# Relational passes that sum feature-major into 96 nodes per eight tiles, with the second layer's products made block by block inside the first pass

## Chip, cores and metric

One Trainium2 chip, one core. The metric is the device time of one execution in microseconds (us), the median of the runs. Engines are named as in the profile: PE is TensorE, DVE is VectorE, ACT is ScalarE, POOL is GpSimd, and SP is the engine whose queue issues most of the transfers.

## What is computed

A stack of four graph layers on 6250 nodes with 128 features and 106250 edges (src, dst, and one of 8 relations each), the edges sorted by dst. The change concerns the second, a relational layer of two hops on h, the normalised features:

```python
def _rgcn_layer(h, src, dst, et, W, root_w, b, N):
    xw = jnp.einsum('ni,rio->rno', h, W)
    cnt = jnp.zeros((W.shape[0], N), h.dtype).at[et, dst].add(1.0)
    msg = xw[et, src] / cnt[et, dst][:, None]
    agg = jax.ops.segment_sum(msg, dst, num_segments=N)
    return agg + h @ root_w + b
...
for l in range(hop):
    W = jnp.einsum('rb,bio->rio', comp[l], bases[l])
    h = _rgcn_layer(out, src, dst, et, W, root[l], bias[l], N)
    h = jnp.maximum(h, 0.0) if l < hop - 1 else h
    out = SELF_WEIGHT * out + (1.0 - SELF_WEIGHT) * h
```

SELF_WEIGHT is 0.5, and there are two hops. The self loops have relation 8, so each node also takes its own features through W[8]; the kernel adds that matrix to root.

## The kernel before

Nodes are padded to 50 blocks of 128 (`NB`; 49 hold nodes), edges to 832 tiles of 128 (`TILES`), four tiles to a group (`GT`, 208 groups). X, H, A and O are SBUF arrays of 128 partitions by 6400 columns; the node is the partition, and block b has columns 128 b on.

The program has seven stages: preparation (edges turned, repeats counted, adjacency scattered by POOL), normalisation and two dense layers by adjacency, normalisation and the two relational hops, normalisation and a dense layer, normalisation and a layer of anchors with its own pass of 832 gathers. The engines run programs of their own that meet at semaphores; each goes in the order in which it is written, and no scheduler moves anything.

A hop has two parts. **The product loop** (`block_loop` with `hop(l)` L1141 on PE, `evacuate` L824 on ACT and L1851 on DVE): each of 50 blocks of H is staged, turned by PE, copied out by ACT, and multiplied with the eight matrices of the layer in two products of 512 columns. DVE and ACT copy one half each to one of four buffers `xw_out`, and `store_xw` (SP, L549) stores 512 KB to `xw_table`, a row for each relation and node.

**The pass** (`gather_pass` L603 on POOL, `stage_pass` L674 on ACT, `sum_pass` L977 on PE and L1438 on DVE) starts when all 50 stores have landed (L650). POOL gathers each tile's 128 rows of `xw_table` by an indirect transfer; group g goes to buffer g % 4, when ACT has copied its indices to `stage`, which ACT does when the group four back is summed. DVE makes a window for each tile, 128 edges by 256 nodes (two blocks from the group's first on), with the edge's weight where edge and node meet. PE multiplies: the window is the stationary side and the gathered rows move, in two halves, so that the sums come out with the node as partition:

```python
for h in range(2):
    for j in range(GT):
        last = nc.tensor.matmul(bank[g % 2][:, h * P:(h + 1) * P],
                                S3[g % 2][:, j, h * P:(h + 1) * P], G3[g][:, j, :],
                                start=(j == 0), stop=(j == GT - 1))
```

DVE adds the 256 columns to A at the block. A is cleared ahead of each pass (L1448), and O ahead of the second (L1880). Beside the pass, once per round of four groups, ACT, PE and DVE work on one block's own part: turn, multiply with root, add.

Behind pass 1 stand a test for a fallback pass (`if_rest`, `rest_pass`; not taken with these inputs), two DVE operations over all 6400 columns (L1886, L1887), which give the new H, then the second product loop. Behind pass 2 stand the test, one such operation on X (L1890), and `layer_norm`.

Of the kernel before, what the change touches and what calls it, by code (L numbers as in the profile page):

```python
# [6 lines left out]
I32 = mybir.dt.int32  # L7
# [17 lines left out]
LOOK = GROUPS + 1  # L25
# [27 lines left out]
def gnn_stack(nc, x, src, dst, edge_type, Wl1, bl1, Wr1, gamma0, beta0, Wl2, bl2, Wr2,  # L53
# [3 lines left out]
    with ctx:  # L57
# [11 lines left out]
        xw_table = dram("xw_table", [R * NPAD, P])  # L69
# [32 lines left out]
        dl = sb("dl", COLS)  # L102
        wt = sb("wt", COLS)
# [23 lines left out]
        S3 = [S[:, i * GT * 2 * P:(i + 1) * GT * 2 * P].rearrange("p (j d) -> p j d", d=2 * P) for i in range(2)]  # L127
        dst_b = [tail[:, i * GT * P:(i + 1) * GT * P].bitcast(I32) for i in range(2)]
# [17 lines left out]
        rows = sb("rows", 9 * P)  # L146
        BL1, GA0, BE0, BL2, B10, B11, B2, GA2, BE2 = (rows[:, i * P:(i + 1) * P] for i in range(9))
# [4 lines left out]
        own_in, own_T = tail[:, 1024:1024 + P], tail[:, 1024 + P:1024 + 2 * P]  # L152
# [34 lines left out]
        flag1 = H[:, 5 * COLS:5 * COLS + 16]  # L187
        base_s = [tail[:, l * 4 * P:(l + 1) * 4 * P].rearrange("p (n o) -> p n o", n=4) for l in range(2)]
# [51 lines left out]
        repeats_summed = sem("repeats_summed")  # L240
# [36 lines left out]
        adj_free = sem("adj_free")  # L277
# [13 lines left out]
        rows_done = sem("rows_done")  # L291
        residual = sem("residual")
        centred = sem("centred")
        squared = sem("squared")
        mixed = sem("mixed")
# [17 lines left out]
        own_staged = sem("own_staged")  # L313
        own_transposed = sem("own_transposed")
        own_copied = sem("own_copied")
        own_multiplied = sem("own_multiplied")
        own_added = sem("own_added")
# [50 lines left out]
        HOP1, HOP2, PROJ, ANCHOR = range(4)  # L368
        BY_DVE, BY_ACT = (PROJ,), (HOP1, HOP2, ANCHOR)
# [4 lines left out]
        steps_before = lambda i, of=range(4): sum(steps_of(l) for l in of if l < i)  # L374
        NORM_ACT_STEPS = (NB - NORM_DVE) // 5
        stores_at = lambda place: (NB - place + 3) // 4
        blocks_of = lambda g: 4 if not isinstance(g, int) or g < DENSE - 1 else 1
# [54 lines left out]
        def _(sp):  # L432
# [31 lines left out]
            for a, arr in enumerate((src, dst, edge_type)):  # L464
# [15 lines left out]
                (BL1, bl1), (GA0, gamma0), (BE0, beta0), (BL2, bl2), (B10, bias1[0, :]), (B11, bias1[1, :]),  # L480
                (B2, b2), (GA2, gamma2), (BE2, beta2), (ab[:, 0:A5], attn_b), (ab[:, A5:], edge_b))]
            loads += [(b1c[:, :], b1.rearrange("(p o) -> p o", o=1))]
# [9 lines left out]
            def load_adjacency(q, groups):  # L492

                for g in groups:
# [4 lines left out]
                    if q == TO_GIN and g == 0:  # L499
                        sp.wait_ge(adj_free, 1)  # L500
# [56 lines left out]
            for l in range(2):  # L557
# [4 lines left out]
                for b in range(NB // 4 * 4, NB):  # L562
                    store_xw(l, b, b * P, b % 4)
# [1475 lines left out]
```

## Time and profile before

| | us |
|---|---|
| median of 3 runs | 5803.4 (5802.76 to 5804.81) |
| the profiled execution | 5803.5, of which the span is 5801.6 |
| first product loop | 1762.0 to 1863.5 |
| pass 1, first to last gather | 1863.5 to 2908.2 |
| between the passes | 2908.2 to 3030.7 |
| pass 2 | 3030.7 to 4080.7 |

The rows come from one profiled execution, times counted from the start of its span. A group of rows for a line gives how many instructions ran, their busy time and the mean of one; "idle before" is what the engine waited ahead of them, and the arrow names who ended the wait. "issue" means that nothing in the profile ended it.

### The profile page before, as it was taken

To read this page: it belongs to the slowest core of one execution; us is meant where nothing else is said; L and a number is where in the kernel's file an instruction comes from. 1 tells how busy PE (TensorE), PEld (TensorE's weight loads), DVE (VectorE), ACT (ScalarE), POOL (GpSimd) and SP (SyncE) were. 2 spreads that over 40 slices of the span, in tenths; PEclk is the share of its full clock that TensorE was granted. 3 is DMA by queue.
4 is the path that set the end of the run, shared out by engine and by line. 5 is a ranking of instruction groups with operands and counts; after the bars stand their busy time and mean duration, and the time that the engine had idled before them with its cause. 6 is when DMAs were issued, how large, how long until landed. Compare 5 with 4: busy or idle time off the path is not lost. (4 is left out here: it accounts for less than half of the span.)

```text
span 5801.6 us, 76856 instructions
## 1 busy us (share of the span) xinstructions
PE 3557.5 (61%) x22333; PEld 2524.7 (44%) x22334; DVE 2272.6 (39%) x5694; ACT 1055.0 (18%) x2618; POOL 3231.9 (56%) x3335
## 2 busy tenths in 40 slices
PE   4358345439987555655575555555699455555556
PEld 2134123224443555555535555555344244444444
DVE  7630000050024333333343333333400556666665
ACT  0010000010004000000030000000100156666664
POOL 5777777600001777777717777777100057777774
PEclk8778677669998777777787777777799667777776
DMA  8421101222216121122262112112322022222222
GB/s 231 110 90 45 44 22 44 42 80 101 89 67 188 52 52 52 52 52 52 52 187 52 52 52 52 52 52 52 116 93 89 22 46 54 56 55 56 56 54 55
DMA packets 375419, 409.52 MB, mean 71 GB/s; under 512 B 93927, under 2 KB 310070, under 8 KB 365366
## 3 DMA queue, kind: packets, MB, share of 16 engines
q1 hardware_dynamic: 268854, 295.86, 16.3%
q0 software_dynamic: 106496, 112.78, 8.9%
q8 instruction: 39, 0.64, 0.0%
q14 instruction: 30, 0.25, 0.0%
HBM read 300.42 MB, written 107.98 MB: 70 GB/s over the span
## 5 line engine op out<-in xcount | busy, mean ns | idle before, releaser
L600 POOL DMA_INDIRECT GS<-xw_table,stage x1664 | 1588.3, 954 | 1354.1 <-issue 1186.6
L989 PE MATMUL psum<-GS 128*128 128x128 f32 x6656 | 1190.5, 353 | 885.0 <-issue 379.2
L989 PEld LDWEIGHTS psum<-GS 128*128 128x128 f32 x6656 | 1102.3, 259 | 979.9 <-issue 433.6
L1047 PE MATMUL psum<-HA,HT 128*128 128x512 fp8e4 (+1 forms) x5733 | 1215.2, 374 | 487.0 <-DMA HA<-adj 423.0
L600 POOL DMA_INDIRECT HA<-p_table,stage x832 | 799.0, 960 | 857.9 <-DMA p_table<-HT 593.7
L1047 PEld LDWEIGHTS psum<-HA,HT 128*128 128x128 bf16 x5733 | 551.1, 100 | 1125.3 <-issue 473.1
L621 POOL DMA_INDIRECT adj<-cell_value,cell_i x832 | 843.2, 1013 | 293.0 <-issue 249.7
L1444 DVE TENSOR_SCALAR GS<-iota,dl,wt 128x256 f32<-128x256 f32 x1672 | 597.4, 419 | 301.4 <-issue 301.4
L1458 DVE TENSOR_TENSOR HA<-HA,psum 128x256 f32 x416 | 174.7, 420 | 1007.7 <-PE psum L989 1007.4
L1667 DVE SCALAR_TENSOR_TENSOR GS<-psum,keep,O 128x512 f32<-128x512 f32 (+1 forms) x26 | 18.7, 720 | 1171.5 <-PE psum L1064 807.7
L680 ACT ACTIVATE stage<-cell_i 128x4 int32 (+1 forms) x416 | 85.0, 205 | 1944.0 <-PE psum L989 1944.0
L1186 PE MATMUL psum<-HA 128*128 x1696 | 89.8, 175 | 376.2 <-ACT HA L713 220.7
L1192 PE MATMUL psum<-O 128*128 128x245 f32 x832 | 248.9, 458 | 57.2 <-DVE O L1964 57.2
L1192 PE MATMUL psum<-O,HA 128*128 128x245 f32 x832 | 248.9, 458 | 56.5 <-DVE O L1964 56.5
L1186 PEld LDWEIGHTS psum<-HA 128*128 128x128 bf16 x1696 | 79.8, 103 | 412.1 <-issue 398.5
L1945 DVE TENSOR_SCALAR HT<-iota,dl 128x256 bf16<-128x256 f32 x832 | 250.0, 370 | 0.0
L780 ACT ACTIVATE GS<-psum 128x512 f32<-128x512 f32 (+1 forms) x26 | 14.9, 573 | 1260.0 <-PE psum L1064 855.0
L1964 DVE TENSOR_TENSOR O<-HA,psum 128x980 f32<-128x980 f32 x208 | 242.8, 1167 | 0.0
L1192 PEld LDWEIGHTS psum<-O 128*128 128x128 f32 x832 | 189.7, 238 | 83.0 <-issue 59.5
L1192 PEld LDWEIGHTS psum<-O,HA 128*128 128x128 f32 x832 | 189.9, 238 | 82.4 <-issue 58.8
L1705 DVE SCALAR_TENSOR_TENSOR GS<-psum,keep,O 128x512 f32<-128x512 f32 (+1 forms) x13 | 9.4, 720 | 378.3 <-PE psum L1057 378.3
L1970 DVE TENSOR_REDUCE HA<-psum 128x80 f32<-128x240 f32 x52 | 21.2, 408 | 343.2 <-DMA HA<-p_table,stage 343.2
(295 smaller groups left out, 3464.2 us busy)
## 6 DMA issues: line engine op xcount, KB each, us to landing
HA<-adj SPq DMA_DIRECT2D x39, 1600.0 KB, 6.5
HA<-adj SPq DMA_DIRECT2D x39, 1536.0 KB, 9.8
HT<-dst_rows SPq DMA_DIRECT2D x212, 256.0 KB
xw_table<-HT SPq DMA_DIRECT2D x100, 512.0 KB, 4.0
adj<-O SPq DMA_DIRECT2D x13, 3136.0 KB, 26.8
GS<-xw_table,stage POOLq DMA_INDIRECT x1664, 2.5
adj<-cell_value,cell_i POOLq DMA_INDIRECT x832, 2.1
HA<-p_table,stage POOLq DMA_INDIRECT x832
```

Of the source, the lines that this page charges most:

```text
L600: nc.gpsimd.indirect_dma_start(out=to, out_offset=None, in_=table, in_offset=bass.IndirectOffsetOnAxis(ap=idx, axis=0)).then_inc(done, 16)
L621: nc.gpsimd.indirect_dma_start(out=adj, out_offset=bass.IndirectOffsetOnAxis(ap=cell_i[:, t:t + 1], axis=0), in_=cell_value[:, t:t + 1].bi ...
L680: nc.scalar.activation(stage[g][:, :], idx[:, bass.ds((it * 4 + g) * GT, GT)], ACT.Copy).then_inc(idx_staged, 1)
L989: last = nc.tensor.matmul(bank[g % 2][:, h * P:(h + 1) * P], S3[g % 2][:, j, h * P:(h + 1) * P], G3[g][:, j, :], start=(j == 0), stop=(j = ...
L1047: nc.tensor.matmul(bank[s][:, 0:w], Hs4[:, b, t, :], adj_tile[s][:, b * GW:b * GW + w], start=(b == 0 and t == 0), stop=(b == SRCS - 1 and ...
L1186: last = nc.tensor.matmul(bank[4 + u][:, t * B5:(t + 1) * B5], oht_l3[:, g, h, j * P:(j + 1) * P], Qp[:, bass.ds(at[g] * B5 + h * B5, B5)] ...
L1192: return nc.tensor.matmul(bank[2][:, 0:245], lo_l3[u][:, t, :], M_l3[:, t, :], start=False, stop=False, skip_group_check=True)
L1444: last = V.tensor_scalar(S3[s][:, j, :], iota[:, :], dl[:, bass.ds(k * GT + j, 1)], wt[:, bass.ds(k * GT + j, 1)], ALU.is_equal, ALU.mult)
L1458: V.tensor_tensor(to, to, bank[g % 2][:, 0:2 * P], ALU.add).then_inc(sums_added, 1)
L1945: V.tensor_scalar(S_l3[:, t, :], iota[:, :], dl[:, bass.ds(it * L16 + t, 1)], None, ALU.is_equal)
L1964: V.tensor_tensor(M_l3[:, at, :].rearrange("p j (d a) -> p j d a", a=A5), hi_l3[:, at, :].unsqueeze(3).broadcast_to([P, GT, 49, A5]), b5[: ...
L1970: then(V.reduce_sum(z5, bank[4 + u][:, 0:L16 * B5].rearrange("p (j t a) -> p j a t", t=PARTS, a=A5), AX.X), lambda: source_rows(2))
```

## The change

**Sums.** The roles in the product are swapped: the gathered rows are the stationary side, the window moves. The sums come out feature-major (the feature is the partition, the node the column). A window has 96 columns and belongs to a pair of groups (eight tiles), at the first node of the pair in place of the first block; a new flag takes the fallback pass where a pair spans more. A now holds features by nodes.

**Products beside the first pass.** In the first product loop PE makes a third product per block, the self part, which goes to A with the bias (so A isn't cleared); O takes the turned block. In pass 1, from round 5 (`LAG`) on, block `it - 5` is finished: DVE combines relu(A) and O into `hop_sum`; PE makes from it the second layer's products and self part; ACT and DVE copy them out, ACT to A for the second layer; SP stores the block to a table of its own (`xw_tables[1]`). Blocks 47 and 48 come behind the pass. `Wcat[1]` is halved in the preparation, as `hop_sum` is twice the new H.

**Pass 2** updates X block by block: combine, turn back on PE, add. The operations over all columns, DVE's clearings and the second product loop go; POOL clears O once, behind its gathers.

**Order.** ACT copies the indices of a round (16 tiles) at once, POOL waits for the group four back itself, its loop has 32 gathers, and the fallback's test stands ahead of the pass.

```diff
@@ gather_pass (POOL)
+                with pool.Fori(0, ITERS // 2) as i2:
+                    for u in range(2):
+                        it = i2 * 2 + u
+                        pool.wait_ge(idx_staged, ITERS * l + it + 1)
                         pool.sem_inc(pool_turn, 1)
-                        for j in range(GT):
-                            gather(G3[g][:, j, 0:P], table, stage[g][:, j:j + 1], gathered[g])
+                        for g in range(4):
+                            pool.wait_ge(windows_summed, GROUPS * l + it * 4 + g + 1)
+                            pool.sem_inc(pool_turn, 1)
+                            for j in range(GT):
+                                t = g * GT + j
+                                gather(G3[g][:, j, 0:P], table, stage16[u][:, t:t + 1], gathered[g])
...
+            gather_rest(REST_HOP1, (xw_tables[0], P))
+            gather_pass(0, xw_tables[0])
+            pool.wait_ge(hop_stored, 16 * (HOP_BLOCKS + 1))
+            pool.wait_ge(pads_stored, 16)
+            gather_rest(REST_HOP2, (xw_tables[1], P))
+            gather_pass(1, xw_tables[1])
+            pool.wait_ge(combined, 2 * HOP_BLOCKS)
+            nc.gpsimd.memset(O[:, :], 0.0).then_inc(rest_cleared, 1)
@@ SP
+            with sp.Fori(0, HOP_BLOCKS) as b:
+                sp.wait_ge(hop_evac_d, b + 2)
+                sp.sem_inc(sp_turn, 1)
+                sp.wait_ge(hop_evac_a, b + 2)
+                sp.dma_start(xw_rows(1, sp.snap(b * P, min_val=0, max_val=(HOP_BLOCKS - 1) * P)),
+                             xw_out[0].rearrange("p (r f) -> p r f", f=P)).then_inc(hop_stored, 16)
@@ ACT, beside pass 1
+            def evacuate_next(b):
+                act.wait_ge(hop_multiplied, b + 1)
+                act.wait_ge(hop_stored, 16 * b + 16)
+                nc.scalar.activation(xw_out[0][:, 4 * P:8 * P], bank[3][:, :], ACT.Copy)
+                nc.scalar.activation(A[:, bass.ds(b * P, P)], bank[4][:, 0:P], ACT.Identity,
+                                     bias=hop_bias[:, 1:2]).then_inc(hop_evac_a, 1)
@@ block_loop (ACT)
+                    if i == HOP1:
+                        act.wait_ge(evac_d, n + 1)
                     nc.scalar.activation(tT[s][0:parts, 0:w], bank[6 + s][0:parts, 0:w], ACT.Copy).then_inc(t_copied, 1)
@@ PE
+            def next_products(b):
+                pe.wait_ge(combined, b + 1)
+                pe.wait_ge(hop_evac_d, b + 1)
+                pe.wait_ge(hop_evac_a, b + 1)
+                pe.sem_inc(pe_turn, 1)
+                own = hop_sum[:, :]
+                for c in range(2):
+                    nc.tensor.matmul(bank[2 + c][:, :], own, Wcat[1][:, c * 4 * P:(c + 1) * 4 * P], start=True, stop=True)
+                nc.tensor.matmul(bank[4][:, 0:P], Wcat[1][:, R * P:(R + 1) * P], own, start=True, stop=True).then_inc(hop_multiplied, 1)
...
+                        for g in (2 * h, 2 * h + 1):
+                            pe.wait_ge(gathered[g], 64 * (ITERS * l + it + 1))
+                            pe.sem_inc(pe_turn, 1)
                             for j in range(GT):
+                                t = (g % 2) * GT + j
+                                last = nc.tensor.matmul(bank[h][:, 0:WINDOW], G3[g][:, j, :], S_pair[h][:, t, :],
+                                                        start=(t == 0), stop=(t == 2 * GT - 1))
+                            last.then_inc(windows_summed, 1)
+                        if h == 0 and block is not None:
+                            of_block(block)
@@ DVE
-                V.memset(A, 0.0).then_inc(sums_added, 1)
...
+                    for h in range(2):
+                        k = it * 2 + h
+                        windows(k + 1, 1 - h)
+                        dve.wait_ge(windows_summed, GROUPS * l + 2 * k + 2 + CREDIT)
+                        dve.wait_ge(sums_added, PAIRS * l + k + 2)
+                        to = A[:, bass.ds(at[h], WINDOW)]
+                        V.tensor_tensor(to, to, bank[h][:, 0:WINDOW], ALU.add).then_inc(sums_added, 1)
+                        if block is not None:
+                            beside[h](block)
...
+                V.tensor_copy(xw_out[turn[1]][:, 0:4 * P], bank[2 + 2 * s][:, :])
+                V.tensor_scalar(at_block(A, m), bank[s][:, 0:P], hop_bias[:, 0:1], None, ALU.add)
+                return V.tensor_copy(at_block(O, m), tT[s][:, 0:P])
+            def combine_first(b):
+                dve.wait_ge(hop_evac_d, b + 1)
+                V.scalar_tensor_tensor(hop_sum[:, :], at_block(A, b), 0.0, at_block(O, b), ALU.max, ALU.add).then_inc(combined, 1)
+            def evacuate_next(b):
+                dve.wait_ge(hop_multiplied, b + 1)
+                dve.wait_ge(hop_stored, 16 * b + 16)
+                V.tensor_copy(xw_out[0][:, 0:4 * P], bank[2][:, :])
+                V.tensor_copy(at_block(O, b), hop_sum[:, :]).then_inc(hop_evac_d, 1)
+            def combine_second(b):
+                V.scalar_tensor_tensor(hop_sum[:, :], at_block(O, b), 0.5, at_block(A, b), ALU.mult, ALU.add).then_inc(combined, 1)
+            def add_turned(b):
+                dve.wait_ge(hop_turned, b + 1)
+                V.scalar_tensor_tensor(at_block(X, b), bank[6][:, 0:P], 0.5, at_block(X, b), ALU.mult, ALU.add).then_inc(hop_added, 1)
...
+            block_loop(HOP1, evacuate)
+            rest_pass(REST_HOP1, xw_i, wt)
+            sum_pass(0, (combine_first, evacuate_next))
+            dve.wait_ge(hop_evac_a, HOP_BLOCKS + 1)
+            rest_pass(REST_HOP2, xw_i, wt)
+            sum_pass(1, (combine_second, add_turned))
```

How the instructions stand, at the two places of which the next sections speak. POOL at the start of pass 1, before (GS is the gather buffers; four gathers per index tile `stage0` to `stage3`, sixteen to a round):

```order
L604 UNCONDITIONAL_BRANCH
L604 ISA
L600 DMA GS<-xw_table,stage0 128x128 x4
L607 REGISTER_ALU
L600 DMA GS<-xw_table,stage1 128x128 x4
...
L604 COMPARE_AND_BRANCH
L428 TENSOR_LOAD rest_i
L428 ISA x2
L428 COMPARE_AND_BRANCH
```

and in the change:

```order
L439 TENSOR_LOAD rest_i
L439 ISA x2
L439 COMPARE_AND_BRANCH
...
L626 ISA
L632 ISA
L621 DMA GS<-xw_table0,stage16_0 128x128 x4
...
L629 REGISTER_ALU
L632 ISA
L621 DMA GS<-xw_table0,stage16_1 128x128 x4
...
L626 COMPARE_AND_BRANCH
```

The load of the flag `rest_i` and its branch moved from behind the gathers to ahead of them, and two rounds now stand between the branches of the loop.

PE in a round of pass 1, before (`x8` are the products of a group; L996 and L1000 turn and multiply the block's own part):

```order
L989 MATMUL psum<-GS 128x128 x8
L996 MATMUL psum<-ident,HT 128x128
L983 REGISTER_ALU
L989 MATMUL psum<-GS 128x128 x8
...
L998 REGISTER_ALU
L1000 MATMUL psum<-Wcat0,HT 128x128
L1002 REGISTER_ALU
L1002 COMPARE_AND_BRANCH
```

and in the change (`x8` are the products of a pair of groups):

```order
L1046 MATMUL psum<-GS 128x96 x8
L1019 REGISTER_ALU
L1025 MATMUL psum<-Wcat1,HT 128x512 x2
L1026 MATMUL psum<-HT,Wcat1 128x128
L1039 REGISTER_ALU
L1046 MATMUL psum<-GS 128x96 x8
L1054 REGISTER_ALU
L1054 COMPARE_AND_BRANCH
```

The second layer's products now stand between the two pairs of a round, and the block's turn and product of before are gone.

## Rows read from the trace of the kernel before

**Rows 1.** Stages: window, length, busy us (instructions) per engine, granted clock, DMA share, GB/s.

```profile
1762.00:1863.50 101.50, 94.62 (x250) 42.25 (x250) 38.72 (x51) 48.94 (x156) 0.01 (x1) 0.95 0.90 258
1863.50:2908.20 1044.70, 615.74 (x3462) 568.97 (x3462) 387.51 (x1139) 64.45 (x303) 791.45 (x832) 0.77 0.20 52
2908.20:3030.70 122.50, 97.91 (x267) 45.00 (x266) 54.49 (x59) 48.94 (x155) 0.06 (x2) 0.89 0.75 215
3030.70:4080.70 1050.00, 611.93 (x3462) 565.50 (x3462) 407.19 (x1194) 65.29 (x303) 796.75 (x832) 0.78 0.20 52
...
4674.00:5737.00 1063.00, 581.83 (x4889) 489.19 (x4889) 717.29 (x2145) 692.34 (x1463) 798.37 (x832) 0.72 0.25 55
```

**Rows 2.** Line L600, the gathers: shortest, median and longest ns, first and last start.

```profile
L600 POOL DMA_INDIRECT GS<-xw_table,stage x1664: 938/944/6452, 1863.5 to 4079.7; - x185
```

**Rows 3.** List of waits: total us, times, longest us, POOL at its gathers.

```profile
POOL GS L600 <- issue: 1186.6, 1515, 725.2
...
POOL HA L600 <- issue: 263.4, 828, 2.0
```

**Rows 4.** POOL in order of time: start us, us, instruction, idle before and releaser.

```profile
1863.49 2.26 POOL L600 DMA_INDIRECT GS<-xw_table,stage  x1 [725.19 <-issue]
...
2907.29 0.94 POOL L600 DMA_INDIRECT GS<-xw_table,stage  x1 [0.30 <-issue]
3030.67 0.94 POOL L600 DMA_INDIRECT GS<-xw_table,stage  x1 [122.44 <-DMA xw_table<-HT]
...
3033.17 6.45 POOL L600 DMA_INDIRECT GS<-xw_table,stage  x1 [0.30 <-issue]
...
4079.74 0.94 POOL L600 DMA_INDIRECT GS<-xw_table,stage  x1 [0.30 <-issue]
```

**Rows 5.** DVE in order of time, around the starts and ends of the passes.

```profile
1857.28 0.69 DVE L1855 COPY HT<-psum 128x512 f32<-128x512 f32 x1 [1.03 <-PE psum L1146]
1859.37 5.39 DVE L1448 MEMSET HA<- 128x6400 f32 x1 [1.40 <-issue]
...
2914.17 0.42 DVE L1458 TENSOR_TENSOR HA<-HA,psum 128x256 f32 x1 [3.88 <-PE psum L989]
2915.47 6.83 DVE L1886 SCALAR_TENSOR_TENSOR HT<-HA,O 128x6400 f32<-128x6400 f32 x1 [0.89 <-DVE HA L1458]
...
3033.27 5.39 DVE L1448 MEMSET HA<- 128x6400 f32 x1 [1.28 <-issue]
...
4095.89 2.51 DVE L1378 BATCH_NORM_STATS2 GS<-X  x10 [0.35 <-DVE X L1890]
```

**Rows 6.** PE in order of time, in pass 1 and at its end.

```profile
2302.23 2.02 PE L989 MATMUL psum<-GS 128*128 128x128 f32 x16 [1.27 <-issue]
...
2331.01 0.63 PE L1000 MATMUL psum<-Wcat,HT 128*128 128x128 f32 x2
...
2910.99 3.02 PE L989 MATMUL psum<-GS 128*128 128x128 f32 x16 [2.66 <-DVE GS L1444]
```

**Rows 7.** PE in order of time, start of the first product loop.

```profile
1763.30 2.07 PE L1145 MATMUL psum<-Wcat,GS 128*128 128x512 f32 x2 [0.15 <-ACT GS L730]
1765.17 1.91 PE L1146 MATMUL psum<-Wcat,GS 128*128 128x512 f32 x2
...
1769.54 1.02 PE L1145 MATMUL psum<-Wcat,GS 128*128 128x512 f32 x2
1770.40 1.02 PE L1146 MATMUL psum<-Wcat,GS 128*128 128x512 f32 x2
...
1771.37 1.02 PE L1145 MATMUL psum<-Wcat,GS 128*128 128x512 f32 x2
```

**Rows 8.** Groups by line and form, DVE in pass 1 (1863 to 2908).

```profile
L1864 DVE SCALAR_TENSOR_TENSOR O<-psum,rows 128x128 f32 x50 | 14.3, 287 | 0.0
...
L1860 DVE TENSOR_SCALAR HA<-HA x50 | 12.2, 244 | 0.0
```

**Rows 9.** DMA issues: line, count, KB each.

```profile
HT<-dst_rows SPq DMA_DIRECT2D x212, 256.0 KB
```

More of the change, by code:

```diff
@@ L24 @@
 GROUPS = TILES // GT
-LOOK = GROUPS + 1
+PAIRS = GROUPS // 2
+WINDOW = 96
+LAG = 5
+TRASH_COL = 6300
 WINDOWS = NB // 2
@@ L145, in gnn_stack @@
         W1s, W2s = sb("W1s", P), sb("W2s", P)
-        rows = sb("rows", 9 * P)
-        BL1, GA0, BE0, BL2, B10, B11, B2, GA2, BE2 = (rows[:, i * P:(i + 1) * P] for i in range(9))
+        rows = sb("rows", 7 * P)
+        BL1, GA0, BE0, BL2, B2, GA2, BE2 = (rows[:, i * P:(i + 1) * P] for i in range(7))
+        hop_bias = sb("hop_bias", 2)
         b1c = sb("b1c", 1)
@@ new lines, in stage_pass, with iteration @@
+            def stage_pass(l):
+                def iteration(it, u, last=False):
+                    if not last:
+                        stage_columns(l, it + 1, 1 - u)
+                    if l == 0 and not is_block(it, *range(LAG)):
+                        evacuate_next(it - LAG)
+                stage_columns(l, 0, 0)
+                for it in range(LAG + 1):
+                    iteration(it, it % 2)
+                with act.Fori((LAG + 1) // 2, ITERS // 2 - 1) as i2:
+                    for u in range(2):
+                        iteration(i2 * 2 + u, u)
+                iteration(ITERS - 2, 0)
+                iteration(ITERS - 1, 1, last=True)
+                if l == 0:
+                    for b in range(IN_PASS, HOP_BLOCKS):
+                        evacuate_next(b)
@@ L1005, in sum_pass @@
                     iteration(it, None)
+                with pe.Fori(LAG, ITERS) as it:
+                    iteration(it, it - LAG)
+                for b in range(IN_PASS, HOP_BLOCKS):
+                    of_block(b)
             def rest_pass(z):
@@ L1462, in sum_pass, with iteration @@
-                with dve.Fori(0, NB) as it:
-                    iteration(it, beside)
-                with dve.Fori(NB, ITERS) as it:
-                    iteration(it, ())
-                dve.wait_ge(sums_added, LOOK * (q + 1) + 1)
+                def iteration(it, block):
+                    at = [dve.value_load(pair_i[0:1, bass.ds(it * 2 + h, 1)], min_val=0, max_val=TRASH_COL) for h in range(2)]
+                    for h in range(2):
+                        k = it * 2 + h
+                        windows(k + 1, 1 - h)
[5 more added lines that the diff above has]
+                            beside[h](block)
@@ L1468, in _ @@
+                with dve.Fori(0, LAG) as it:
+                    iteration(it, None)
+                with dve.Fori(LAG, ITERS) as it:
+                    iteration(it, it - LAG)
+                dve.wait_ge(sums_added, PAIRS * (l + 1) + 2)
+                for b in range(IN_PASS, HOP_BLOCKS):
+                    for step in beside:
+                        step(b)
             class Steps:
```

311 lines of the change are left out of this document (124 added, 187 removed).

## Prediction

> **What bounds the kernel now.** I read the table of stages first. Each of the two relational passes (the two stretches of about 1045 us) gathers 832 tiles of 128 rows, and in both GpSimd (POOL) has exactly 832 instructions, against 37 to 39% busy for VectorE and 6% for ScalarE [rows 1]. TensorE shows 616 us of busy time there, but with gaps, as the waits tell. Next the gathers one by one: the median lasts 944 ns [rows 2], and in the list of waits POOL's idle time before a gather is put down to "issue", that is, to nothing the profile shows: 1186.6 us in 1515 gaps, of which one is the 725.2 us before the first gather of the kernel; the others are (1186.6 - 725.2) / 1514 = 0.305 us each [rows 3]. So a gather costs 0.944 + 0.305 = 1.249 us, 832 of them 1039 us, and the passes take 1044.7 and 1050.0 [rows 1]. **Both passes go at the rate at which POOL issues gathers;** TensorE, VectorE and ScalarE work in their shadow. What TensorE or VectorE does faster inside a pass is therefore worth nothing by itself.
>
> Outside the passes POOL waits. Between them lie 122.4 us, in which the next gather waits for the stores of the table: the last gather of pass 1 ends at 2908.2, the first of pass 2 starts at 3030.7 [rows 4]. In it the last sums are added, two vector operations on 6400 columns (6.83 us the first) make the new node features [rows 5], and 50 blocks of products are made and stored (the stage from 2908.2 to 3030.7 has the DMA engines busy at 0.75) [rows 1]. The reader is to see that this stretch is serial: no gather can run before the last store.
>
> **The change part by part**, against the profiled execution (5803.5 us, of which 5801.6 are span; the median of the runs is 5803.4, so they are the same thing).
>
> *The gap between the passes.* The second layer's products for 47 of 49 blocks now run inside pass 1, and two blocks remain behind it. I walk the tail from the end of the last gather (time 0). Before, the last sum started at 2.8 (2910.99 - 2908.23) and took 3.02 us [rows 4, 6]. Now it is four products of 96 columns in place of eight of 128, so I take 1.5 us: 4.3. The add of 96 columns and the wake-up: 4.7 (0.16 between PE's end and DVE's start in [rows 5, 6], and 0.26 of the 0.42 that 256 columns take). The copies of block 46: 5.5. From the end of such a copy to the release of who waits for the store took 5.5 us at the end of the first product loop (1857.97 to 1863.49) [rows 4, 5]; 5.4 for one store in an idle queue. There is one output buffer, so block 47 is copied out at 11.0 to 11.8, stored at 17.2, block 48 copied at 18.1 and stored at 23.5. The products themselves hide under the stores: two of 512 columns take 3.6 us where TensorE starts out of idleness (2.07, then 1.91: its clock at 1.2 GHz) and 1.9 further on in that loop (1.02 each, at 2.4; the stage has a granted clock of 0.95) [rows 1, 7]. POOL now tests the flag for the fallback pass ahead of a pass instead of behind it, so the load of the flag and the branch stand on the path; VectorE's same test and a semaphore took 0.89 us in its tail [rows 5], which I take. **New gap 24.4, so -98.0.** Ends: 20 if a store takes 4.0 us in place of 5.4; 34 if nothing overlaps (5.5, a store of 5.4, two blocks of 0.35 + 4.0 + 0.8 + 5.4 = 10.6 one behind the other, and twice 0.9 for the flag).
>
> *The first product loop.* It gets a third product per block, 128 columns. The loop is TensorE's: 1.83 us a block, 0.86 from start to start of each 512-column product [rows 7]. Eight 128-column products of this type take 2.02 us in the pass where they are quickest, at 2.4 GHz (x16, as each is two instructions) [rows 6], so 0.25 each, 50 x 0.25 = 12.5. Ends: a quarter of 0.86 is 0.21, 10.8 in all; 0.63, the slowest row for one such product [rows 6], gives 31. I take 0.25, as TensorE has no gaps in this loop. VectorE gets two 128-column operations per block: 0.69 + 0.29 + 0.24 = 1.22 us [rows 5, 8] of a step of 2.08, and hidden. ScalarE's copy of the next transposed block now waits for them. It would be ready some 1.5 us behind the end of a product, and the product that needs it starts 2.2 behind: 0.7 spare. The last store is issued 0.5 later. With 0.9 for POOL's flag test at the first pass: **+13.9.** The two new operations on the shifted destinations sit where VectorE waits for the first product anyway.
>
> *Inside the passes.* Per 20 us round (16 gathers) TensorE had 32 products of 128 columns and now has 16 of 96, and in pass 1 three more per block; VectorE had 16 windows of 256 columns and now has 16 of 96. POOL waits for the sum of four groups back directly, where ScalarE used to wait for it and copy the indices. A buffer is gathered into 15 us behind its last gather. Its sum can wait for: landing (2.8), on TensorE the block's products that now stand ahead of group 2 (4 at most), which wait for VectorE's add and combination (1). That is 8 of 15, so POOL still waits for nothing, and the rate of 1.249 stands. The store per block goes through SP's queue, which is otherwise empty there.
>
> *What held single gathers.* The first gather of pass 1 took 2.26 us and ended 1.0 behind VectorE's clearing of A (1859.37 to 1864.76); the third of pass 2 took 6.45, and the second clearing of A (3033.27 to 3038.66) lies within it [rows 4, 5]. Both clearings go, as products write A: -1.3 and -5.5. The mean gather is 951 and 958 ns (791.45 and 796.75 by 832) [rows 1] against the median of 944, which leaves some 4.5 and 6 us a pass beside these two; with narrower windows I take 2 back in each. **Pass 1 -3.3, pass 2 -7.5.** Ends: no gain in the means, and the pauses of the third rival.
>
> New in pass 1 are the copies of each finished block from SBUF to SBUF, into O. If each of the 49 held a gather up for its whole length, 0.24 us, the pass would lose 12 us. But 50 operations of that kind and size stand in pass 1 already, 12.2 us in all [rows 8], and the mean gather is only 7 ns above its median; I take nothing, and keep the 12 us as a rival. The Trainium skill, page "SBUF — State Buffer", section "Who interferes with whom", has the rule that speaks for the rival: copies and tensor_scalars in a two-port mode lock GpSimd out of a port that the two share, for the whole instruction. By that rule the sum would be 5713.
>
> *The tail of pass 2.* Before, from the end of the last gather (4080.7) to the first statistics (4095.9) 15.2 us passed [rows 4, 5], with an operation on X of 6400 columns in it, like the one of 6.83 us. X is now updated block by block in the pass. Left are the add (4.7), the update of block 46 (0.3), two blocks of combining, turning and adding (1.3 each, from operations of 0.29 and wake-ups of 0.1 to 0.2), 0.3 to start: 7.9. **-7.3.** POOL's new clearing of O (VectorE's took 5.39) runs beside 40 us of normalising; if that cover were gone it would cost its 5.4 once.
>
> *At nothing:* the flags, pair minima and halved weights of the preparation. POOL's scatter of the adjacency runs beside it to 1138.3 us (1863.49 - 725.19) [rows 4], and the first layer needs that whole.
>
> **Sum:** -98.0 + 13.9 - 3.3 - 7.5 - 7.3 = -102.2, and 5803.5 - 102.2 = **5701 us**, a ratio of 1.018. A measurement of this kernel can tell some 0.2% (12 us) from no change.
>
> **The rivals.** *1. The gap or the loop comes out long* (chance 0.17): a gap of 34 (+10), or a step of 2.4 in the first loop because ScalarE's new wait binds (50 x 0.32 = +16): 5711 to 5727. For it: the blocks' chain has five hand-overs, and a loop that TensorE fills to the last gap has no other cover. Against: 0.7 us spare.
>
> *2. Gathers held up by copies* (0.05): 5713, as above.
>
> *3. Pauses in the new gather loop* (0.17). The pass of the last layer has the one loop with 32 gathers a round, a form that the new passes take over; there POOL's "issue" gaps sum to 263.4 in 828, the longest 2.0 [rows 3]: 263.4 - 828 x 0.305 = 11 us that the loops of 16 don't have. If the form makes them, both passes lose 11: 5723.
>
> *4. Slower: the chain of a block becomes the round* (0.05). In pass 1 the next block's products wait for the copies of this one, and these for the store before. I count 1 + 4 + 1 + 5.4 = 11 us in a round of 20. Once it exceeds 20, each us costs 47, and beyond 22 the change loses what it gained; at 24, 5701 + 188 = 5889. What would do it is a store of 512 KB that takes 14 us beside the gathers in place of 5.4. Against: in the last pass 212 loads of 256 KB, four per round, stand beside the gathers [rows 9], and POOL's mean is 0.960 us (798.37 by 832) [rows 1].
>
> *5. The flag trips* (0.01): a pair of groups spans 96 nodes or more. 1024 edges at 17 a node span 60, so this doesn't happen; it would cost many milliseconds.
>
> *6. Hardly a gain from the gap* (0.03), if blocks fall behind and most are left for the end: near 5790.
>
> **How the numbers follow.** The forecast's case has 0.52, 5688 to 5713: below, a gap of 20 (-4.4), 0.21 a product (-1.7), no excess in the gathers (-6). Rivals 1 to 3 bring the upper end to 5735 (two of them together). **Range 5688 to 5735**, which leaves out rivals 4 to 6. Faster 0.92, within 0.2% 0.02, slower 0.06 (rivals 4 and 5).
>
> **What would show it.** Right: the first gather of pass 1 at 1877, of pass 2 at about 2943, some 24 us behind the last of pass 1; 1042 us a pass; 2.08 us a block in the first loop; statistics 8 us behind the last gather. Wrong: gathers that wait for TensorE's sums; a store that lands later than 10 us; gaps of 1.5 us between gathers; POOL's gathers near 1 us; a gap over 40.

## The result, and the profile after

| | before | changed |
|---|---|---|
| median of 8 runs each, us | 5802.9 (5801.5 to 5807.8) | 5688.4 (5686.1 to 5690.0) |
| profiled execution, span | 5801.6 | 5683.7 |

The ratio of the changed kernel to the one before is 0.9802, with an interval of 0.9791 to 0.9812: 114.4 us less by the medians. The forecast was 5701, 102.2 less. What was measured lies at the very lower edge of the range of 5688 to 5735. The direction and the stretches were right; the size was 12 us short, and one cause was wrong.

The table of stages of the changed kernel, cut at the same five places as [rows 1] (first product loop, pass 1, gap, pass 2, tail to the first statistics), with the same columns:

```profile
1758.00:1870.37 112.37, 104.66 (x350) 55.49 (x350) 59.85 (x167) 53.83 (x152) 0.00 (x0) 0.97 0.83 238
1870.37:2909.13 1038.76, 538.90 (x1937) 404.70 (x1937) 285.04 (x1069) 51.04 (x144) 785.54 (x832) 0.58 0.28 76
2909.13:2929.87 20.74, 8.22 (x24) 4.39 (x22) 6.91 (x24) 1.92 (x6) 0.00 (x1) 0.75 0.30 80
2929.87:3969.22 1039.35, 434.73 (x1703) 377.28 (x1703) 258.26 (x1022) 10.78 (x50) 786.13 (x832) 0.50 0.20 52
3969.22:3977.26 8.04, 2.94 (x10) 2.15 (x10) 1.47 (x6) 0.00 (x0) 1.16 (x2) 0.50 0.22 31
```

The granted clock fell from 0.77 and 0.78 to 0.58 and 0.50 in the passes, and nothing was lost by it there: POOL sets their pace, 832 gathers at 785.54 / 832 = 0.944 us and the gaps of 0.30 between them. Against the terms of the prediction (before, from the gathers' rows: 101.4 from the loop's first staging, 1044.7, 122.4, 1050.0, 15.2):

| stretch | before | after | difference | predicted |
|---|---|---|---|---|
| first product loop | 101.4 | 112.4 | +11.0 | +13.9 |
| pass 1 | 1044.7 | 1038.8 | -6.0 | -3.3 |
| gap | 122.4 | 20.7 | -101.7 | -98.0 |
| pass 2 | 1050.0 | 1039.4 | -10.7 | -7.5 |
| tail of pass 2 | 15.2 | 8.0 | -7.2 | -7.3 |
| sum | | | -114.5 | -102.2 |

The sum of the five agrees with the difference of the medians. The two profiled spans differ by 117.9; 4.1 of that lies ahead of the first product loop (1762.10 to 1758.00) and is put down to the run: in the later runs, whose changed kernels differ in nothing ahead of it, the loop starts anywhere from 1759.4 to 1765.4.

The gathers of the changed kernel, one line for all of them (shortest, median and longest ns, as [rows 2]):

```profile
L621 POOL DMA_INDIRECT GS<-xw_table,stage x1664: 940/944/1016, 1870.4 to 3968.3; - x185
```

The longest fell from 6452 ns to 1016. The gap, on DVE in order of time (start, us; idle before and releaser in brackets), behind the last gather, which ended at 2909.13:

```profile
2913.66 0.25 DVE L1501 TENSOR_TENSOR HA<-HA,psum 128x96 f32 x1 [7.90 <-PE psum L1046]
2913.84 0.69 DVE L1921 COPY HT<-psum 128x512 f32<-128x512 f32 x1
...
2919.41 0.69 DVE L1921 COPY HT<-psum 128x512 f32<-128x512 f32 x1 [4.36 <-PE psum L1026]
...
2923.75 0.69 DVE L1921 COPY HT<-psum 128x512 f32<-128x512 f32 x1 [3.18 <-DMA xw_table<-HT]
```

and PE's products of blocks 47 and 48 in the same stretch:

```profile
2915.20 3.75 PE L1025 MATMUL psum<-Wcat,HT 128*128 128x512 f32 x4 [1.77 <-DVE HT L1916]
2918.74 0.64 PE L1026 MATMUL psum<-HT,Wcat 128*128 128x128 f32 x2
2920.71 1.96 PE L1025 MATMUL psum<-Wcat,HT 128*128 128x512 f32 x4 [1.34 <-DVE HT L1916]
```

Up to block 46's copies the walk of the prediction holds to 0.1 us. Then two things come out otherwise. Block 47's copies wait for PE, not for a store: its products run at the 1.2 GHz level and take 4.2 us (2915.20 to 2919.38). Block 48's copies do wait for a store, but they start 3.5 us behind the end of block 47's copies (ACT's idle time there is 3.47), where the prediction put 5.4.

From the last copies' end (2924.6) to the first gather (2929.87) 5.3 us pass, but POOL doesn't see the store later than the others do. Its load of the flag, which stands behind the wait for the store, starts 3.4 us behind the copies (line L439 on POOL in this stretch: shortest, median and longest ns, first and last start):

```profile
L439 POOLq TENSOR_LOAD <-rest_i x1: 298/298/298, 2928.0 to 2928.0; - x1
```

The other 1.8 us are POOL's own way from the release to the gather: 0.7 for the flag, and 1.1 into the loop and to the gather's start.

### The profile page after: what moved, and what is told of

It reads as the page before. It is cut to its first block and busy times, and to the rows that moved or that the text cites. A ratio compares the mean times of both kernels' runs of the same rounds, so it can differ in the third digit from the quotient of the medians.

```text
span 5683.7 us, 66783 instructions
## 1 busy us (share of the span) xinstructions
PE 3215.6 (57%) x18898; PEld 2138.6 (38%) x18899; DVE 1992.5 (35%) x5547; ACT 944.9 (17%) x2054; POOL 3221.6 (57%) x3336
## 5 line engine op out<-in xcount | busy, mean ns | idle before, releaser
L621 POOL DMA_INDIRECT GS<-xw_table,stage x1664 | 1571.7, 945 | 1259.1 <-issue 1181.7
L1046 PE MATMUL psum<-GS 128*128 128x96 f32 x3328 | 773.3, 409 | 1034.0 <-DMA GS<-xw_table,stage 1015.8
L1046 PEld LDWEIGHTS psum<-GS 128*128 128x128 f32 x3328 | 696.8, 310 | 1109.7 <-issue 1109.7
L1501 DVE TENSOR_TENSOR HA<-HA,psum 128x96 f32 x208 | 53.0, 255 | 1381.7 <-PE psum L1046 1381.7
L1487 DVE TENSOR_SCALAR GS<-iota,HT,wt 128x96 f32<-128x96 f32 x1680 | 429.1, 351 | 163.6 <-issue 162.7
L711 ACT ACTIVATE stage<-cell_i 128x16 int32 (+1 forms) x104 | 22.2, 215 | 1264.4 <-PE psum L1046 1264.4
L1025 PE MATMUL psum<-Wcat,HT 128*128 128x512 f32 x196 | 179.6, 1072 | 50.5 <-DVE HT L1916 50.5
L747 ACT ACTIVATE HA<-HT,neg_row 128x512 bf16<-128x512 int32 x212 | 151.1, 713 | 13.2 <-issue 9.5
```

What stands on the lines that cost most here:

```text
L621: nc.gpsimd.indirect_dma_start(out=to, out_offset=None, in_=table, in_offset=bass.IndirectOffsetOnAxis(ap=idx, axis=0)).then_inc(done, 16)
L747: nc.scalar.activation(to[0], dst_b[g % 2][:, :], ACT.Abs, bias=neg_row[0][:, bass.ds(k, 1)])
L1025: nc.tensor.matmul(bank[2 + c][:, :], own, Wcat[1][:, c * 4 * P:(c + 1) * 4 * P], start=True, stop=True)
L1046: last = nc.tensor.matmul(bank[h][:, 0:WINDOW], G3[g][:, j, :], S_pair[h][:, t, :], start=(t == 0), stop=(t == 2 * GT - 1))
L1487: last = V.tensor_scalar(S_pair[s][:, j, :], iota[:, 0:WINDOW], dl_pair[:, bass.ds(k * 2 * GT + j, 1)], wt[:, bass.ds(k * 2 * GT + j, 1)], ...
L1501: V.tensor_tensor(to, to, bank[h][:, 0:WINDOW], ALU.add).then_inc(sums_added, 1)
```

## The experiments

The stretches of each run, from its own trace, taken as above (us; a dash where the run was not made for it):

| run | loop | pass 1 | gap | pass 2 | tail |
|---|---|---|---|---|---|
| before, cleared early | 101.5 | 1045.4 | 122.4 | 1048.3 | 15.0 |
| wide windows in pass 2 | 112.4 | 1041.4 | 21.2 | 1044.5 | 8.0 |
| own part in pass 1 | 102.2 | 1041.8 | 21.1 | 1042.1 | 8.3 |
| LAG 15 | 112.3 | 1041.2 | 70.8 | 1041.6 | 18.6 |
| changed kernel again | 112.2 | 1039.2 | 22.7 | 1039.7 | 8.3 |
| own part again | 102.2 | 1039.5 | 23.0 | 1039.7 | 8.1 |
| clearing each round | 112.4 | 1039.0 | 21.1 | 1039.3 | - |
| copy of 2688 each round | 112.3 | 1039.0 | 21.1 | 1087.4 | - |
| two clearings at the start | 112.3 | 1039.1 | 20.8 | 1039.4 | 8.1 |
| copy of 1024 each round | 112.3 | 1038.9 | 20.8 | 1046.9 | - |
| 14 stores a block | 112.3 | 1449.2 | 125.0 | 1039.9 | 8.0 |
| no flag | 111.0 | 1039.1 | 20.6 | 1039.3 | 8.3 |
| clearing, wide windows | 112.3 | 1041.4 | 21.1 | 1047.3 | 8.0 |
| before, spare clearing | 101.3 | 1045.2 | 122.6 | 1045.8 | 15.2 |

The first four ran on one chip, the next four together, the next four together, and so the last two. A pass of the changed kernel is 1038.8 to 1039.7 in some of these calls and 1041.2 to 1042.1 in the others (a gather's median is 0.947 us there in place of 0.944), so passes are compared inside a call. Of the changed kernel run again, a gap of 20.7 to 21.2 was expected; it took 22.7, of which more below.

### The first product loop: the third product moved into pass 1

```diff
@@ PE, first_products
-                return nc.tensor.matmul(bank[s][:, 0:P], Wcat[0][:, R * P:(R + 1) * P], tT[s][:, 0:P], start=True, stop=True)
@@ PE, behind next_products(b)
+                nc.tensor.matmul(bank[5][:, 0:P], Wcat[0][:, R * P:(R + 1) * P], O[:, bass.ds(b * P, P)], start=True, stop=True).then_inc(own_made, 1)
@@ DVE, evacuate: A gets the bias alone
-                V.tensor_scalar(at_block(A, m), bank[s][:, 0:P], hop_bias[:, 0:1], None, ALU.add)
+                V.tensor_scalar(at_block(A, m), tT[s][:, 0:P], 0.0, hop_bias[:, 0:1], ALU.mult, ALU.add)
@@ DVE, combine_first
+                V.tensor_tensor(at_block(A, b), at_block(A, b), bank[5][:, 0:P], ALU.add).then_inc(own_in, 1)
```

> The changed kernel with the third product (the first layer's self part) moved from the first product loop into pass 1: the loop writes the bias alone to A, TensorE multiplies the next block's self part behind each block's products, VectorE adds it ahead of combining. Theory (the loop is TensorE's, a third product costs 0.20 to 0.21 us a block; pass 1 has room for one product and one add per 20 us): the step falls from 2.05 to 1.83 to 1.85, the loop from 112.4 to about 102.3, pass 1 stays at 1038.8, the gap grows by 0.3 us for each of the two blocks behind the pass, and the time is about 5679. Rival (ScalarE's new wait for VectorE's block, not TensorE, sets the step of the loop): the step stays at 2.0 or more and the time at 5688.

Measured: loop 102.2, 10.1 less than in the other changed kernels of the call; pass 1 0.4 to 0.6 longer than theirs. The step falls from 2.05 to 1.83 us, 0.22 a block and 11.0 in 50 blocks; 0.9 of it is lost again behind the loop, where the start of the last copies and the first gather now lie 8.06 apart in place of 7.15 (why was not followed). So the loop is TensorE's to the last gap, ScalarE's new wait costs nothing, and the third product costs 0.22 us a block, where 0.25 was taken. The time, 5688.3, is not the 5679 that was expected: the passes took some 3 us more each than in the result, and the changed kernel as it is was not run beside it. The same kernel once more, beside the changed one:

> The kernel with the self part's product moved into pass 1, again, on one chip with the changed kernel. Theory: faster than it by the loop's 10.2 us, less 0.3 to 0.5 in the gap: a ratio of 1.0017 between the two. Rival (the gain is lost in pass 1 or taken back by the chip's spread): within 2 us of the changed kernel.

Measured: 5684.8 (5683.0 to 5687.1) against 5693.7 (5690.9 to 5696.9) for the changed kernel on that chip, 8.9 us less, where 9.7 to 9.9 were expected; against the kernel before 0.9786 (0.9773 to 0.98) and, in the first call, 0.9788 (0.9774 to 0.9801). This version beats both.

### The flag

> The changed kernel without the flag tests and fallback passes of the two relational passes, on every engine (they aren't taken with these inputs; left out is the fallback alone). The prediction priced the test at 0.9 us on the path, once per pass. As priced: 0.9 us off the loop (112.3 to 111.4) and 0.9 off the gap. Theory from the trace of the change (from the last copies to the first gather 7.15 us in place of 6.21, of which 0.5 is the copy into O ahead of the store): about 0.4 off each.

```diff
-            gather_rest(REST_HOP1, (xw_tables[0], P))
-            gather_rest(REST_HOP2, (xw_tables[1], P))
```

(and `rest_pass` of both on PE and DVE). Measured: 1.3 us off the loop's end, 0.2 off the gap (110.96 and 20.59, against 112.26 and 20.78 in the same call). The 0.2 is not the flag's price: in this run block 48's products took 3.47 us, in the runs with two clearings and with copies of 1024, from the same call, 1.96. From the last copies' end to the first gather 4.5 us pass in place of 5.3. So the flag costs 1.3 at the first pass and 0.75 at the second, together 2.1, nearer the price (1.8) than the 0.8 read from the trace.

### The gap: ten more blocks behind each pass

```diff
-LAG = 5
+LAG = 15
```

> The changed kernel with LAG 15 in place of 5: ten more blocks are finished behind each pass. Theory from the trace of the change (VectorE and ScalarE see a store landed 3.5 us behind their copies; 4.35 us from the copies of one block to those of the next): the gap grows from 20.7 by 10 x 4.35 to about 64 us. As the prediction priced it (5.4 for a store and 0.9 for copies, 6.3 a block): 84 us. With nothing overlapped, as at its upper end (10.6 a block): 127 us. The tail of pass 2 grows by 10 x 1.06 from 8.0 to about 18.6 us. The time: about 5742, 5762 or 5805. The passes themselves stay at 1039 us.

Measured: gap 70.8, (70.8 - 21.1) / 10 = 5.0 us a block, between the trace's 4.35 and the 6.3 of the prediction. Two of DVE's copies, of blocks 38 and 39, show why:

```profile
2929.59 0.69 DVE L1921 COPY HT<-psum 128x512 f32<-128x512 f32 x1 [3.85 <-PE psum L1026]
...
2933.94 0.69 DVE L1921 COPY HT<-psum 128x512 f32<-128x512 f32 x1 [3.20 <-DMA xw_table<-HT]
```

A block takes 4.35 us where the store ends the wait (once 6.1) and 4.6 to 5.6 where PE does, whose two products of 512 columns take 1.95 us at the higher level of the clock, 3.75 at the lower, and values between the two in other blocks. The products don't hide under the stores; either one can come last. So the gap itself varies, 20.6 to 23.0 us: in the second run of the changed kernel, with 22.7, block 48's products too ran at 3.75, which made 1.1 of the 2.0 us more; most of the rest is the last sum, which ended 0.8 later behind the last gather. The tail grew by the 10.6 that was expected, and the time, 5759.1, lies between the first two figures.

### The gathers: what held them

The prediction put two long gathers of [rows 4] down to VectorE's clearings, and took 2 us a pass for the rest.

> The kernel before, with A cleared by GpSimd while it waits for the table's stores in place of by VectorE at the start of each pass. Theory (the clearing holds a gather up until it ends): the first gather of pass 1 falls from 2.26 to about 1.0 us and the third of pass 2 from 6.45 to about 1.0, the two passes shrink by 1.3 and 5.5 us, and the time goes from 5803 to about 5796. The small excess of the other gathers stays (some 5 us a pass). Rival (a gather at that place is slow for another reason, a cold queue for instance): the long gathers stay and the time stays at 5803.

```diff
@@ POOL
+                pool.wait_ge(xw_stored[0], 16 * (stores_at(0) * l + 1))
+                nc.gpsimd.memset(A, 0.0).then_inc(sums_added, 1)
@@ DVE, sum_pass
-                V.memset(A, 0.0).then_inc(sums_added, 1)
```

Measured: 5805.7 against 5812.8, the 7 us less that were expected, a ratio of 0.999 (0.9981 to 0.9999). The gathers of 2.26 and 6.45 us are gone, and a new one has come: the first of pass 2 takes 2.34 us and ends 0.97 behind the end of the clearing of O (at 3025.81 for 5.39). In the kernel before, the same clearing lay over two gathers of 0.94 at the same place. That doesn't fit a clearing that holds gathers.

> The changed kernel with a clearing of 5376 unused columns by VectorE (some 4.5 us by the 5.39 us of 6400) put into each of the 47 rounds of pass 2 that have a block. Theory (a clearing by VectorE holds the gather that starts under it until it ends, 5.5 us the most seen for 5.39): each round has one gather of 3 to 5.5 us in place of 0.944 and pass 2 takes 140 to 210 us more, about 1180 to 1250 in place of 1040. Rival (the two long gathers were long because they were the first of their pass): 1040, all gathers at 0.94 to 1.1.

```diff
@@ DVE, iteration, behind each block
+                            if l == 1 and h == 1:
+                                V.memset(T[:, 1024:6400], 0.0)
```

Measured: pass 2 stays at 1039.3, the longest gather at 1.03. The expectation failed by 140 us. POOL and DVE in one round:

```profile
3400.94 4.54 DVE L1505 MEMSET HT<- 128x5376 f32 x1 [1.07 <-issue]
3402.01 0.94 POOL L621 DMA_INDIRECT GS<-xw_table,stage  x1 [0.30 <-issue]
```

> The changed kernel with two clearings by VectorE, of 5376 and of 6400 unused columns, ahead of its first windows of pass 2, from about 2925 to 2935 us, over the first four gathers. Theory (a clearing holds gathers where the pass has just started, as in the kernel before, and not in its middle): one or two of the first gathers of pass 2 are 2 to 6 us long and end about 1.0 us behind a clearing's end; pass 2 takes 2 to 6 us more than 1039 to 1042. Rival (the clearing was never the cause, and the long gathers of the kernel before have another one): all gathers stay at 0.94 to 1.1.

```diff
+            dve.wait_ge(pads_stored, 16)
+            V.memset(T[:, 1024:6400], 0.0)
+            V.memset(H, 0.0)
             sum_pass(1, (combine_second, add_turned))
```

Measured: 1039.4, no gather over 1.02, though the second clearing begins 0.1 us into the third gather, just as in the kernel before:

```profile
2937.46 0.95 POOL L621 DMA_INDIRECT GS<-xw_table,stage  x1 [0.30 <-issue]
2937.56 5.39 DVE L1941 MEMSET HA<- 128x6400 f32 x1 [1.28 <-issue]
```

So the clearing by itself is not the cause. What the three held gathers had in common was the instruction behind the clearing: a window of 256 columns. Behind the clearing of O that let two gathers pass stood another clearing, that of A.

> The changed kernel with windows of 256 columns in pass 2 (as in the second run) and one clearing of 6400 unused columns directly ahead of the first of them, from about 2932 to 2937 us, over the first gathers of pass 2. New theory (a gather is held not by the clearing itself but from the moment VectorE's next instruction, a window of 256 columns, is lined up behind it; it ends 0.96 to 1.0 us behind the clearing's end, as in three cases of the kernel before and of its first variant): the first gather, or the one that the clearing's start falls on, is 2.5 to 6.5 us long and ends 0.95 to 1.05 behind the clearing's end. Rival (the window's width has nothing to do with it): no gather over 1.1, as with two clearings and windows of 96.

Its windows are those of the run on wide windows below, with `V.memset(H, 0.0)` directly ahead of the first. Measured, POOL and DVE at the start of pass 2:

```profile
2937.13 5.39 DVE L1941 MEMSET HA<- 128x6400 f32 x1 [2.30 <-issue]
2940.12 3.36 POOL L622 DMA_INDIRECT GS<-xw_table,stage  x1 [21.09 <-issue]
2942.43 3.78 DVE L1488 TENSOR_SCALAR HT<-iota,HT,wt 128x256 f32<-128x256 f32 x12
```

The first gather is held to 2943.48, 0.96 behind the clearing's end.

> The kernel before with a clearing of one unused column put between the clearing of A and the first window, in both passes. New theory (what counts is which instruction stands next on VectorE; two clearings in a row let gathers through, as the clearing of O followed by that of A did): the gathers of 2.26 and 6.45 us fall to about 1.0, pass 1 takes about 1043.4 and pass 2 about 1044.5, though A is still cleared over the same gathers. Rival (A's clearing holds them by itself): 2.2 to 2.4 and 6.4 to 6.5 us come again.

```diff
                 V.memset(A, 0.0).then_inc(sums_added, 1)
+                V.memset(spare[:, :], 0.0)
```

Measured: both long gathers are gone, with A cleared over the same gathers as before; pass 2 takes 1045.8 in place of the 1050.0 of the kernel before on another chip. POOL and DVE there:

```profile
3036.70 0.95 POOL L601 DMA_INDIRECT GS<-xw_table,stage  x1 [0.30 <-issue]
3036.86 5.39 DVE L1449 MEMSET HA<- 128x6400 f32 x1 [1.28 <-issue]
```

So a clearing holds the gather for as long as it runs when a wide window is lined up directly behind it, and not by itself. Why windows of 96 columns behind a clearing don't is not settled.

The rest of the excess:

> The changed kernel with windows of 256 columns written in pass 2 (TensorE still reads 96 of them); pass 1 as in the change. Theory (the wide window writes of VectorE are what lengthened some 80 gathers of each pass of the kernel before by 60 ns): pass 2 again has about 80 gathers over 0.955 us in place of 28, and takes 1039.4 + 5 = 1044 us; pass 1 stays at 1038.8 with 14 such gathers. Rival (the lengthening came with something else that the change took out: the number of products, the copies of ScalarE, the adds of 256 columns): pass 2 stays at 1039.4 with about 28 long gathers.

```diff
-V.tensor_scalar(S_pair[s][:, j, :], iota[:, 0:WINDOW],
+V.tensor_scalar(S_wide[s][:, j, :] if l else S_pair[s][:, j, :], iota[:, 0:2 * P if l else WINDOW],
```

(TensorE's line is changed to match; the wide windows lie in another buffer, T.) Measured: 100 gathers over 0.955 in pass 2, against 33 in its pass 1 and 31 to 41 in pass 2 of the other two changed kernels of the call, and 1044.5 against 1041.6 to 1042.1. The windows' width makes 2.4 to 2.9 us of some 4 to 5; the remainder was not followed.

### Copies beside the gathers

> The changed kernel with a copy of 2688 unused columns from SBUF to SBUF by VectorE put into each of the 47 rounds of pass 2 that have a block; a length of 1.5 to 3 us is an estimate from 0.22 to 0.25 us for 128 columns. Theory of the second rival of the prediction (such a copy holds gathers for its whole length): 47 x 1.5 to 3 us more in pass 2, 70 to 140 us, with one long gather per round. Theory of the forecast (copies cost a gather nothing, since 49 of them in pass 1 left the gathers at 0.944): pass 2 stays within 3 us of that of the changed kernel.

```diff
+                                V.tensor_copy(T[:, 1024:3712], T[:, 3712:6400])
```

Measured: 1087.4, 48 us more, though a copy took only 1.55 us; neither the 3 of the one theory nor the 70 to 140 of the other. One of them:

```profile
3417.31 2.08 POOL L621 DMA_INDIRECT GS<-xw_table,stage  x1 [0.30 <-PE psum L1046]
...
3417.73 1.55 DVE L1505 COPY HT<-HT 128x2688 f32<-128x2688 f32 x1
```

Each of the 46 gathers that a copy overlapped ended 0.11 to 0.13 us behind the copy's end; the copies had begun 0.23 to 0.42 us into them. The Trainium skill, page "SBUF — State Buffer", section "Who interferes with whom", says that a VectorE copy in a two-port mode and GpSimd contend for a shared pair of ports, that whichever issues first has the pair for its whole instruction, and that the other is blocked. The trace agrees as to the end of the lock. It differs on who is held: the gathers had begun first. Of 1.55 us a pass lost 48 / 47 = 1.02 a copy, so some 0.5 of the gather's 0.944 was done while the copy ran (an estimate: by the rows some 0.3 of a gather lay ahead of the copy and 0.12 behind it).

> The changed kernel with a copy of 1024 unused columns in each of the 47 rounds of pass 2, in place of 2688. Theory from the run with 2688 (a gather can't end while such a copy runs: each of the 46 that a copy overlapped ended 0.11 to 0.13 us behind the copy's end, and copies start 0.3 to 0.4 into a gather): the copy takes some 0.69 us, the gather it overlaps ends 0.35 + 0.69 + 0.12 = 1.16 behind its start, 0.2 longer than 0.944, and pass 2 takes 47 x 0.2 = 10 us more. Rival (a gather is held for the copy's whole length): 47 x 0.69 = 32 us more. Rival (held for two thirds of it, 1.02 of 1.55 as with 2688): 47 x 0.45 = 21 us more.

(The same line with `T[:, 1024:2048]` and `T[:, 3712:4736]`.) Measured: 1046.9, 7.5 us more than 1039.4 in the same call, with copies of 0.68: the rule "ends 0.12 behind the copy" holds (10 expected), the two rivals (21 and 32) fall.

The copies of 0.22 us into O, in pass 1 of the changed kernel, show the other side. 14 of 46 begin 0.58 to 0.76 us into a gather and run over its end; there it is the copy that is held, up to 0.42 us long and ending 0.05 behind the gather, which keeps its 0.944:

```profile
2014.21 0.95 POOL L621 DMA_INDIRECT GS<-xw_table,stage  x1 [0.30 <-issue]
2014.80 0.40 DVE L1922 COPY O<-HT 128x128 f32 x1
```

So in these runs a copy that begins early in a gather holds the gather, and one that begins late is held by it.

### The block's chain

> The changed kernel with each block's store of pass 1 done 14 times (13 of them to tables that nobody reads), so that a block's chain exceeds the round. Theory (the fourth rival of the prediction: the next block's copies wait for the store, and beyond a round of 20 us pass 1 goes at the pace of that chain): 14 stores take 3.5 + 13 x 1.7 = 25.6 us by the 1.7 to 2 us a store of the first product loop, with copies and waits 27, so pass 1 takes about 47 x 7 = 330 us more, near 1370. Rival (the gathers themselves slow down beside 150 to 300 GB/s of stores): the gathers' mean rises clearly above 0.96. Rival (the room of four groups takes the longer chain up): 1040.

```diff
+                for spill in spills:
+                    sp.dma_start(spill.rearrange("(r n) f -> n r f", r=R),
+                                 xw_out[0].rearrange("p (r f) -> p r f", f=P)).then_inc(hop_stored, 16)
```

(The waits of POOL, ACT and DVE for a block's store count all 14.) Measured: pass 1 takes 1449, 410 more, not 330: a round is 29.6 us (14 stores at 2.05, and 0.9), and the gathers keep their 0.944. Who ended POOL's waits in that run (total us, times, longest):

```profile
POOL GS L625 <- ACT stage L715: 416.0, 43, 10.1
```

The fourth rival's mechanism is real: a chain of 29.6 us takes the place of the round of 20, and each us of the excess costs some 43 (410 / 9.6), where 47 was predicted. It reaches POOL by way of ACT, whose copy of the next indices stands behind its copies of the block. As the change stands, with one store of 3.5 us, it is far from that.

## What of the prediction held, and where it was wrong

**Right.** What bounds the passes; that the gap would go and nothing take its place (the largest term, -98.0 against -101.7); that the loop would pay for the third product on TensorE; that no chain of a block would reach the round. Rival 3 has nothing for it: inside the passes no gap between two gathers of the 1664 was over 0.33 us with 32 of them a loop, so the form is not what makes the pauses of the last pass.

**Right by luck.** The tail of pass 2, 7.2 us shorter where 7.3 was predicted: its last sum was added at 5.3 and not at 4.7, but a block behind it took 1.06 and not 1.3.

**Wrong, the sizes.** The three parts that missed all fell short of the gain: the passes by 5.9 us, the gap by 3.7, the loop by 2.9.
- Passes: "with narrower windows I take 2 back in each". The excess of the gathers beside the two long ones was 4.5 and 6, as the prediction had worked out, and all of it went: at their median nothing is left. It should have stood in the forecast, not only in the range. The windows' width is shown to make 2.4 to 2.9 of it in pass 2; what made the rest is open. Between chips a pass differs by 2.5 us, but the excess was there on another chip too: pass 1 of the kernel cleared early, without its long gather, took 3.6 to 4.2 more than those of the changed kernels beside it.
- Gap: "5.4 for one store". It was read up to the start of POOL's gather, and so took in POOL's way from the release to the gather: in the row that was read POOL's wait ended 4.5 us behind the copies, and the gather started 1.1 later. In the changed kernel's gap DVE, ACT and POOL are all released 3.4 to 3.5 us behind the copies (why a store took 1.0 longer in the loop of before was not followed). Between the copies of blocks 47 and 48 this made -1.9. "The products themselves hide under the stores" also failed: at 1.2 GHz they take 4.2 us and come last at block 47, which is still 0.7 sooner than the store of the prediction. Behind the last copies 5.3 us passed in place of 5.4 and 0.9: -1.0.
- Loop: 0.25 a product was taken from the pass; the lower end, a quarter of the loop's 0.86, was nearly right (0.22): -1.5. The first two steps of the loop before took 2.6 us more than two of its later ones, those of the changed loop 1.6, which no term had: -1.0. The way from the start of the last copies to the first gather grew from 6.21 to 7.15, by 0.9 and not by 1.4, though the flag alone makes 1.3 of it.

The lower end of the range had been made of nearly these misses, and they all came together.

**Wrong, a cause.** "VectorE's clearing of A" as what held two gathers: a clearing held one only with a wide window directly behind it. The size (-1.3 and -5.5) was right by luck, because the clearings and the wide windows behind them went at once. **Rival 2** had a real mechanism with the wrong measure: a copy that begins early in a gather costs not its whole length but what it reaches beyond the gather's own end, and one that begins late waits itself. The copies into O cost nothing that shows.

## What to carry to other kernels

A hand-over ends where the wait ends, not where the next engine's first visible work begins: read the price of a store at the release, and the way from there on apart. Where terms are read with a lower and an upper end and each has a row that is nearer, take that one for all of them; ends left in the range come together. And where an instruction is held, look at what stands next on the other engine, not only at what runs there: moving one cheap instruction between the two tells them apart.

## What the hardware showed that was not expected

A gather of POOL was held for as long as a 5.39-us clearing ran when a window of 256 columns was VectorE's next instruction (four cases, each ended 0.96 to 0.99 us behind the clearing), and by none of 47 clearings of 4.54 us, nor by two at the start of a pass, without it. A copy of 1.55 us from SBUF to SBUF that began 0.23 to 0.42 us into a gather cost 1.02 us of gathers each time, one of 0.68 some 0.16; copies of 0.22 that began 0.58 to 0.76 into a gather were held by it and cost it nothing. A flag's load and branch put 1.3 us before the gathers of the first pass and 0.75 before those of the second.
